# Row maxima of attention scores: pairs of chunks on two row groups of TensorE, high parts alone, and the row copied by VectorE

### What is the reference?

```python
q_r = einsum('bshq,hqr->bhsr', q_big, W_qr)
k_r = einsum('bld,hdr->bhlr', kv_rope, W_kr)
scores = einsum('bhsr,bhlr->bhsl', q_r, k_r)      # 256 queries x 1601 keys, contraction folded to 64
attn = softmax(scores, axis=-1)                   # needs a bound of each row's maximum for exp
ctx_c = einsum('bhsl,bld->bhsd', attn, kv_rope)
```

### What does the change do?

The chunks' products use the queries' high part alone, 64 contraction rows each. A new tile q_up holds the high part of a step's queries twice, on partitions 0 to 63 and 64 to 127, filled by two DMAs a step, two steps deep. The keys' difference is kept on the first 64 partitions and their sum on the last 64, so that the two products of a chunk stand on different row groups of the array. Chunks come in pairs at tiles 4, 6, 8 and 10, with bank 3 (the row's bank) as a second bank for the difference. VectorE copies the row, at tile 2, in place of ScalarE, and takes the low parts of tiles 1, 4, 8 and 11 instead of 1, 4, 7 and 10. TensorE's loop is cut at each batch (three iterations of two steps, then two steps written out).

```diff
-MAX_AT = [0, 1, 3, 4, 6, 7, 9, 10]
+PAIR_AT = [4, 6, 8, 10]
 NEGATE_AT = 11
 KEY_PAIRS_AT = [4, 5, 8, 9, 11, 12]
-ROW_AT = 3
+ROW_AT = 2
...
-LOW_DVE = [1, 4, 7, 10]
+LOW_DVE = [1, 4, 8, 11]
...
+        q_up = sb("q_up", [P, 2, QB], BF16)
...
+        def dif_bank(c):
+
+            return (6, ROW_BANK)[c % 2]
...
+            def queries_up(l):
+                sp.wait_ge(q_copy[l], H * TH)
+                for n in range(STEPS):
+                    if n >= 2:
+                        sp.wait_ge(sum_ready[l], (n - 1) * MN)
+                    for lo in (0, D):
+                        sp.dma_start(q_up[lo:lo + D, n % 2, :], q2[0:D, n * QB:n * QB + QB]).then_inc(d_q_up[n % 2], 16)
...
+            queries_up(0)
             sp.wait_ge(pv_done[0], STEPS * LT)
...
+            queries_up(1)
             sp.wait_ge(pv_done[1], STEPS * LT)
...
-                def step(it, more=True, last=False):
+                def step(it, more=True):
                     for t in range(LT):
-                        if t in MAX_AT and more:
-                            chunk(it + AHEAD, MAX_AT.index(t))
+                        if t in PAIR_AT and more:
+                            for n in range(2):
+                                c = 2 * PAIR_AT.index(t) + n
+                                chunk(it + AHEAD, c, at=dif_bank(c))
...
-                        if t == ROW_AT and not last:
-                            max_row(it + 1)
...
             def attention(l):
-                def max_chunks(it, c, first=False):
-
-                    for own in range(2):
-                        read, ready = ((dif_set, dif_ready), (mx_read, sum_ready))[own]
-                        at = first_banks(it, c)[own] if first else (6, dve_bank(c))[own]
-                        if not first:
-                            pe.wait_ge(read[l], it * MN + c - own)
-                        elif it * MN + c >= 3:
-                            pe.wait_ge(read[l], it * MN + c - 2)
-                        j = c // len(MCH)
-                        pe.matmul(psum[:, at, 0:MW], q1[:, ds(it * QB + j * P, P)],
-                                  (k_dif, k_sum)[own][:, ds(it // 8 * PK + MCH[c % len(MCH)], MW)],
-                                  start=True, stop=True).then_inc(ready[l], 1)
+                def max_chunks(it, b, slot, c, first=False):
+
+                    if not first and c % 2 == 0:
+                        pe.wait_ge(dif_set[l], it * MN + c)
+                        pe.wait_ge(mx_read[l], it * MN + c)
+                    elif not first and c == 1:
+                        pe.wait_ge(row_set[l], it)
+                    elif first and it * MN + c >= 3:
+                        pe.wait_ge(dif_set[l], it * MN + c - 2)
+                        pe.wait_ge(mx_read[l], it * MN + c - 2)
+                    if c == 0:
+                        pe.wait_ge(d_q_up[slot], 16 * (l * STEPS + 2 - slot) + 16 * it)
+                    banks = first_banks(it, c) if first else (dif_bank(c), dve_bank(c))
+                    at, keys = c // len(MCH) * P, b * PK + MCH[c % len(MCH)]
+                    pe.matmul(psum[:, banks[0], 0:MW], q_up[0:D, slot, at:at + P], k_dif[0:D, keys:keys + MW],
+                              start=True, stop=True).then_inc(dif_ready[l], 1)
+                    pe.matmul(psum[:, banks[1], 0:MW], q_up[D:P, slot, at:at + P], k_sum[D:P, keys:keys + MW],
+                              start=True, stop=True).then_inc(sum_ready[l], 1)
...
-                def step(it, first=False, more=True, last=False):
+                def step(it, b, k, first=False, last=False):
+                    ahead = b + (k + AHEAD) // 8
                     for t in range(LT):
-                        if t in MAX_AT and more:
-                            max_chunks(it + AHEAD, MAX_AT.index(t))
+                        if t in PAIR_AT and ahead < BATCH:
+                            for n in range(2):
+                                max_chunks(it + AHEAD, ahead, k % 2, 2 * PAIR_AT.index(t) + n)
+                        if t == LT - 1 and ahead < BATCH:
+                            pe.wait_ge(dif_set[l], (it + AHEAD) * MN + MN)
                         scores(it, t, first, last)
...
-                step(0, first=True)
-                step(1)
-                pe.wait_ge(kp_set[l], 2 * BATCH)
-                with pe.Fori(1, (STEPS - AHEAD) // 2) as pair:
-                    step(pair * 2)
-                    step(pair * 2 + 1)
-                step(STEPS - 2, more=False)
-                step(STEPS - 1, more=False, last=True)
+                for b in range(BATCH):
+                    if b == 0:
+                        step(0, 0, 0, first=True)
+                        step(1, 0, 1)
+                        pe.wait_ge(kp_set[l], 2 * BATCH)
+                    with pe.Fori(4 * b + (b == 0), 4 * b + 3) as pair:
+                        for k in range(2):
+                            step(pair * 2 + k, b, k)
+                    for k in range(6, 8):
+                        step(8 * b + k, b, k, last=8 * b + k == STEPS - 1)
...
-                    one, other = halves(b)
-                    dst, op = ((k_sum, ALU.add), (k_dif, ALU.subtract))[n]
-                    nc.vector.tensor_tensor(dst[:, b * PK:b * PK + PK], one, other, op).then_inc(kp_set[l], 1)
+                    rows, dst, op = ((slice(D, P), k_sum, ALU.add), (slice(0, D), k_dif, ALU.subtract))[n]
+                    one, other = (half[rows] for half in halves(b))
+                    nc.vector.tensor_tensor(dst[rows, b * PK:b * PK + PK], one, other, op).then_inc(kp_set[l], 1)
...
-                def step(it, first=False, more=True):
+                def max_row(it):
+                    dve.wait_ge(row_ready[l], it + 1)
+                    nc.vector.tensor_copy(q2[D:V1, ds(it * QB, QB)], psum[D:V1, ROW_BANK, :]).then_inc(row_set[l], 1)
...
+                        if t == ROW_AT and not last:
+                            max_row(it + 1)
...
+                        if t in PAIR_AT and more:
+                            for n in range(2):
+                                c = 2 * PAIR_AT.index(t) + n
+                                chunk(it + AHEAD, c, dve_bank(c))
```

More of the change, by code:

```diff
@@ L223, in build @@
         d_x, d_ctx, d_rope = sem("d_x"), sem("d_ctx"), sem("d_rope")
-        d_att = [[sem(f"d_att{l}_{n}") for n in range(6)] for l in range(2)]
+        d_q_up = [sem(f"d_q_up{n}") for n in range(2)]
+        d_att = [[sem(f"d_att{l}_{n}") for n in range(5)] for l in range(2)]
         d_ff0, d_rot, d_gate, d_up, d_down, d_route, d_out = (
@@ L327, in _ @@
             sp.dma_start(kvw[0], a["kv"]).then_inc(d_att[0][4], 16)
-            sp.dma_start(wos[0], a["wo"]).then_inc(d_att[0][5], 16)
+            sp.dma_start(wos[0], a["wo"]).then_inc(d_att[0][4], 16)
             sp.wait_ge(k_turned, len(KV_GROUPS))
@@ L338, in _ @@
             sp.dma_start(kvw[1], a["kv"]).then_inc(d_att[1][4], 16)
-            sp.dma_start(wos[1], a["wo"]).then_inc(d_att[1][5], 16)
+            sp.dma_start(wos[1], a["wo"]).then_inc(d_att[1][4], 16)
             sp.dma_start(wq, a["wq"]).then_inc(d_att[1][3], 16)
@@ L551, in exponentials, with max_row, chunk @@
             def exponentials(l):
-                def max_row(it, at=ROW_BANK):
+                def max_row(it, at):
                     act.wait_ge(row_ready[l], it + 1)
                     nc.scalar.activation(q2[D:V1, ds(it * QB, QB)], psum[D:V1, at, :], ACT.Copy).then_inc(row_set[l], 1)
-                def chunk(it, c, first=False, at=6):
+                def chunk(it, c, at, first=False):
                     act.wait_ge(dif_ready[l], it * MN + c + 1)
@@ L585, in exponentials @@
                 step(STEPS - 2, more=False)
-                step(STEPS - 1, more=False, last=True)
+                step(STEPS - 1, more=False)
             def turned_ctx(l):
@@ L784, in prep_group @@
                     if g == 0:
-                        pe.wait_ge(d_att[l][4], 16)
-                        pe.wait_ge(d_att[l][5], 16)
+                        pe.wait_ge(d_att[l][4], 32)
                         if l == 1:
@@ L977, in attention @@
                             max_row(0, first=True, at=FIRST_ROW_BANK)
-                        max_chunks(n, c, first=True)
+                        max_chunks(n, 0, n % 2, c, first=True)
                 pe.wait_ge(mx_read[l], AHEAD * MN)
@@ L1256, in outputs, with step @@
                                             .broadcast_to([P, 2, 2, D]), ALU.mult).then_inc(out_set[l], 1)
-                def step(it, first=False, more=True):
+                def max_row(it):
+                    dve.wait_ge(row_ready[l], it + 1)
+                    nc.vector.tensor_copy(q2[D:V1, ds(it * QB, QB)], psum[D:V1, ROW_BANK, :]).then_inc(row_set[l], 1)
+                def step(it, first=False, more=True, last=False):
                     for t in range(LT):
@@ L1263, in step @@
                             low(it, LOW_DVE.index(t - 1))
```

(6 more changed lines are left out.)

### What does the profiler show before the change?

One profiled execution on the slowest core, in us unless ns is written; L12 is line 12 of the kernel. 1 busy time (PEld: TensorE's weight loads), 2 busy tenths in 40 slices (PEclk: granted clock), 3 DMA queues, 4 the chain that ended last, 5 costly groups with the idle time before them and its releaser, 6 DMA issues.

```text
span 1449.4 us, 47233 instructions
## 1 busy us (share of the span) xinstructions
PE 1337.4 (92%) x15534; PEld 870.7 (60%) x15788; DVE 935.0 (65%) x2668; ACT 1016.2 (70%) x1818; POOL 768.7 (53%) x709
## 2 busy tenths in 40 slices
PE   6998999999999998677998899999999999879998
PEld 6644666666666667344333566666666666745554
DVE  6678556556556556778987855555555555675565
ACT  2678888888888884453666888888888888631111
POOL 5154666666666672001886567667667667620000
PEclk9999999999999999889999999999999999979999
DMA  9200000000000005000001000000000000300000
GB/s 302 87 2 2 2 0 0 0 0 0 0 0 0 0 1 204 0 1 30 1 0 48 14 2 0 0 0 0 0 0 0 0 0 1 130 1 1 0 16 15
DMA packets 5887, 31.19 MB, mean 22 GB/s; under 512 B 841, under 2 KB 2889, under 8 KB 3529
## 3 DMA queue, kind: packets, MB, share of 16 engines
q1 hardware_dynamic: 5828, 30.35, 6.0%
HBM read 29.30 MB, written 1.05 MB: 21 GB/s over the span
## 4 chain that ended last, share of the span: by engine, by line
POOL 39%; PE 24%; issue 23%; DVE 7%; ACT 3%; POOLq 1%; DMA 1%; SPq 0%; DVEq 0%; ACTq 0%
POOL r_w L419 38%; PE psum L1096 2%; PE psum L1097 2%; PE psum L1095 2%; PE psum L829 1%; PE psum L831 1%; PE psum L830 1%; PE psum L1128 1%; PE psum L870 1%; POOLq L418 1%; PE psum L761 1%; PE psum L1131 1%; PE psum L1130 1%; DVE pr L1205 1%; PE psum L872 1%
## 5 line engine op out<-in xcount | busy, mean ns | idle before, releaser
L419 POOL TENSOR_TENSOR r_w<-pr 128x512 bf16<-128x512 f32 x512 | 540.9, 1058 | 290.1 <-ACT pr L572 277.2
L572 ACT ACTIVATE pr<-psum 128x512 f32<-128x512 f32 x768 | 456.8, 597 | 85.3 <-PE psum L931 54.8
L952 PE MATMUL psum<-v,r_w 128*128 (+2 forms) x3328 | 380.5, 192 | 0.0
L948 PE MATMUL psum<-v,pr 128*128 (+1 forms) x3072 | 355.6, 193 | 4.3 <-DVE r_ctx L1254 2.8
L950 PE MATMUL psum<-v,pr 128*128 (+1 forms) x3072 | 351.4, 193 | 0.0
L948 PEld LDWEIGHTS psum<-v,pr 128*128 128x128 bf16 x3072 | 288.5, 97 | 102.3 <-issue 37.3
L931 PE MATMUL psum<-r_q,k 65*128 (+2 forms) x832 | 316.9, 381 | 19.5 <-issue 9.3
L950 PEld LDWEIGHTS psum<-v,pr 128*128 128x128 bf16 x3072 | 283.4, 97 | 69.6
L952 PEld LDWEIGHTS psum<-v,r_w 128*128 128x128 bf16 (+1 forms) x3328 | 307.4, 98 | 0.0
L1223 DVE CUSTOM_DVE_ANT_0 r_w<-psum,r_w 128x401 bf16<-128x401 f32 x512 | 293.7, 577 | 0.4 <-issue 0.3
L561 ACT ACTIVATE r_w<-psum 128x401 bf16<-128x401 f32 x512 | 258.8, 508 | 14.9 <-PE psum L905 6.7
(11 more groups left out here) (263 smaller groups left out, 2249.7 us busy)
## 6 DMA issues: line engine op xcount, KB each, us to landing
r_q<-in_wq SPq DMA_DIRECT2D x2, 2048.0 KB, 21.5
r_q<-in_kcq SPq DMA_DIRECT2D x2, 1536.0 KB, 21.3
r_w<-in_ff SPq DMA_DIRECT2D x3, 1024.0 KB, 8.4
r_q<-in_down SPq DMA_DIRECT2D x2, 1088.0 KB, 11.9
r_w<-in_gate SPq DMA_DIRECT2D x2, 1056.0 KB, 6.3
r_q<-in_up SPq DMA_DIRECT2D x2, 1056.0 KB, 6.4
r_ctx<-in_wo SPq DMA_DIRECT2D x1, 2048.0 KB, 32.3
r_q<-in_wo SPq DMA_DIRECT2D x1, 2048.0 KB, 12.4
```

The costliest lines, as they stand in the source:

```text
L419: nc.gpsimd.tensor_tensor(exp_low[0:rows, slot, :], exp_f[slot][0:rows], exp_high[slot][0:rows], ALU.subtract).then_inc(low_pool[l], 1)
L572: nc.scalar.activation(exp_f[SLOT_OF[t]][0:ROWS[t]], psum[0:ROWS[t], BANK_OF[t], :], ACT.Exp).then_inc(exp_done[l], 1)
L948: pe.matmul(psum[:, 4, at:at + V1], high, vt[:, 0:V1], start=t == 0 and j == 0, stop=False, skip_group_check=True)
L952: last = pe.matmul(psum[:, 4, at:at + V1], low, vt[:, 0:V1], start=False, stop=t == LT - 1, skip_group_check=True)
```

### How long did it take before?

| what | value |
| --- | --- |
| time, median of three runs | 1455.38 us |
| profiled execution, its own time | 1451.53 us |
| its span | 1449.4 us |
| TensorE busy (matmul) | 1337.4 us, 92% |
| ScalarE busy | 1016.2 us, 70% |
| VectorE busy | 935.0 us, 65% |
| GpSimd busy | 768.7 us, 53% |
| mean granted clock of TensorE | 0.985 |

### What was expected?

TensorE was taken to bound the 64 attention steps of some 13.4 us; at about 13.2 us they gain 13 to 19 us, against 3 to 5 us twice for the queries' first copies: 1445 us, range 1418 to 1472.

### Did it help?

New time over old: 1.036, so slower.

The changed kernel took 1508.03 us (median of four runs, 1501.79 to 1509.87), 1.036 times the kernel before (95% interval 1.0339 to 1.038): 52.5 us slower, where 10 us less had been forecast, and above the range.

A forecast was written before the change was run, and what follows sets the result against it.

The forecast's parts named there:

- a queue that was named and not priced: VectorE, tile 12 to 3 stretch: copied row and outputs come before the first value product; no time given for that wait.
- let ScalarE shed the row: ScalarE, each attention step: without the row of 0.59 us it falls from 12.4 to 11.8 us.
- The TensorE term: Chunk products, each attention step: run side by side they save 8 x 0.17 = 1.3 us, to about 12.0 us.
- The uneven rhythm: Attention step: tiles 4 to 11 take 2.2 us or more per two tiles, tiles 12 to 3 0.80 us each.
- the forecast 13.2: Whole attention step: about 13.2 us after the change, from some 13.4; 13 to 19 us gained over 64 steps.
- The start: Beginning of each attention: waiting for the first copies of the queries costs an estimated 3 to 5 us, twice.
- The other side: Chunk products: row groups don't overlap, pairs' waits add some 0.3 us a step, about 1480 us; slower by over 0.5%: 0.25.

### Why was the prediction wrong?

**The main cause, a queue that was named and not priced.** The prediction let ScalarE shed the row and wrote that the copied row and the outputs come on VectorE before the first value product, but put no time on that wait. There it failed. Moving the copy of the row of negated maxima took 0.59 us from ScalarE and put 0.69 us into VectorE's queue, between the low part of tile 1 and the outputs of the previous step. The outputs ended later by that, TensorE's first value product started only 0.15 us after their end, and the exponential of tile 4 waited 0.82 us in each step for TensorE. With the copy alone put back on ScalarE the kernel took 1460.8 us instead of 1508.0, and the step 13.41 us instead of 14.17: 47 us of a loss of 52.5 hang on the copy's engine. With the copy left on VectorE and only the work ahead of it taken away (low part of tile 0 in place of tile 1), it took 1470.2 us and the step 13.64 to 13.73. That it is the copy's engine and not the pairing of chunks is shown by chunks one by one: 1476.0 us with the copy on ScalarE, 1508.5 with it on VectorE. In the changed kernel TensorE's second chunk also waits 0.37 us for the copy, because it writes the row's bank. That wait ends before the one for the outputs, which costs another 0.28 us, and single chunks, which have no wait for the bank, lose 33 us all the same.

**The TensorE term was mis-sized.** The prediction let TensorE shed 8 x 0.17 = 1.3 us a step if a chunk's two products overlap. They do overlap: they start within 0.02 us of each other. But the loads of weights that are hidden between products of the whole array stand bare on entering and on leaving the row groups, 0.1 us each; a pair of chunks without waits takes 0.58 us in place of 0.71, at most 0.52 us a step (an estimate from four such pairs), and a single chunk saves nothing (0.40 against 0.37). With pairs on all 128 rows and the copy on ScalarE the kernel took 1483.1 us against 1460.8 on row groups. Not all of these 22 us are the row groups': in the steps written out behind the loops the difference is 0.22 us a step, some 12 us over 56 steps (an estimate), and in the loops another 0.34 us comes from loads that stand bare there with 128 rows, and why they do is open. The Trainium skill, "TensorE: Matmul & The Clock Gate", section "The mechanism", has products on different row groups start about 4 ns apart, and a weight load pulled ahead of running products where it goes to another row group or to the background weight buffer; its list of what overlaps names the first of the two alone. The trace agrees on the start (0.00 to 0.02 us apart). In the kernel before, loads of all 128 rows run under products of all 128 rows, 0.03 to 0.17 us ahead of their own product, against that list; there the measurement decides.

**The uneven rhythm held.** Forecast were 2.2 us or a little more for two chunks and two exponentials, and 0.80 us a tile where no chunk stands; the trace has 2.28 and 0.80. With VectorE's chain out of the way (copy on ScalarE) the step was 13.41 us, close to the forecast 13.2 and 0.2 below the 13.6 of before. That it came so close is partly luck: the 13.4 us that the forecast started from was one of the kernel's short steps (they alternate between 13.4 and 13.8), and TensorE saved less than half of the 1.3 us reckoned with.

**The start was too cheap.** Forecast were 3 to 5 us for the first copies of the queries in each attention. The list of waits of the kernel after, in each layer's start, has this (waited for: us in total, times, longest):

```profile
PE psum L924 <- DMA q_up<-r_q: 4.1, 1, 4.1
...
PE psum L924 <- DMA q_up<-r_q: 8.7, 1, 8.7
```

In layer 1 the copies are issued right behind two weight loads of 1 MB. The kernel before waited here too, 2.6 and 4.8 us for VectorE, so the waits themselves grew by 1.5 and 3.9 us. But up to the first step of the first attention 5.1 us more passed than before, between the attentions 10.0, and in the second step of each attention 4.9 in all: 20.0 us, in part at a lower granted clock, where 6 to 10 had been forecast. With the first chunks taken from the old tiles, so that nothing waits for the copies there, the kernel took 1498.1 us, 10 us less. This start is also why the version with the copy on ScalarE still took 1460.8 us against 1454.8: by its trace the steady steps gained 10.6 us and the same stretches lost 20.2.

**The other side was the wrong one.** The way to a slower kernel was to be row groups that don't overlap, 1480 us. The kernel was slower for another reason, and by more.

### What carries over to other kernels?

An operation moved to an engine with idle time costs what it delays behind it in that engine's queue: look up what stands next there and who waits for it, before the busy shares. Packing small products on row groups paid here only where two chunks followed each other, as each change between the whole array and row groups left a weight load bare, 0.1 us on entering and 0.1 on leaving. A copy that feeds a prefetched tile has a first time; ask what waits for that one.

### What did the runs show that was not expected?

The wait at the start came with a loss longer than itself. TensorE did nothing for 4.06 us ahead of the first chunk products, and its granted clock then fell to about half, the 1.2 GHz level; that stretch of the kernel after, and behind it the one of the kernel before (us, busy by engine, granted clock, DMA share, GB/s):

```profile
112.00:126.00 14.00, 9.56 (x41) 3.31 (x41) 9.51 (x51) 9.31 (x20) 1.04 (x1) 0.51 0.09 21
```

```profile
108.00:126.00 18.00, 13.32 (x86) 5.25 (x88) 13.24 (x65) 15.16 (x30) 4.05 (x4) 1.00 0.01 2
```

Before, the gap ahead of these products was 2.61 us and the clock stayed at 1.00; so it did in the run whose first chunks did not wait for the copies, over all of its 100 to 200 us. The second step's last tile came 18.47 us after the first's in the kernel after, 15.34 before, and 16.05 in that run. In the kernel after this step holds a second fall: TensorE waited 2.16 us for VectorE's low part, and the granted clock was 0.50 from 144 to 148 us. With the low part of tile 0 on VectorE in place of tile 1, after the same 4.06 us at the start, this wait was 1.16 us, the clock stayed at 1.00 and the step took 15.53 us. What brings the second fall is open, as in the run whose first chunks did not wait the clock stayed at 1.00 after a wait of 2.2 us.

VectorE's low part took 0.69 us in the kernel before at tile 1 and 1.02 in the kernel after, where GpSimd's own ran into it (513.16 against 512.60 to 513.64); it ended 0.54 us behind GpSimd's. With the copy back on ScalarE it took 1.02 us as well. The Trainium skill, "SBUF — State Buffer", section "Who interferes with whom", says that a VectorE operation with two inputs from SBUF contends with GpSimd's reads; the trace agrees, with 0.33 us.
